# Attention: the inverse norm by logarithm and exponential on ScalarE with one refinement on GpSimd, and the softmax exponential per head with the maximum as its bias

## What was changed

POOL no longer computes s to the power -0.5. ACT computes y = exp(-0.5 ln s) in two activations on 16 columns, and POOL refines it once: rn = (s y y - 3) y, in four small operations, with the first of them ahead of the low part of h, and the addition of the rotation between the second and the third. This rn is -2 times the inverse norm, so the product of q and k carries a factor of 4. The mask and maximum step on DVE therefore scales by -2 and takes the minimum, which leaves -8 times the score; the exponential then has scale -1 and takes the minimum as a bias for each partition, one activation for each head (four of 128 columns instead of one of 512). The subtraction on DVE and its semaphore go. In ACT's order the logarithm and exponential of batch b + 2 stand after the copies of the projections of b + 3 and ahead of the copy of the transposed LO probabilities of b. A call at the start of the phase names one activation table set for both functions.

```diff
--- before.py
+++ after.py
@@ -915,11 +915,12 @@
         ident, mask, wo = r.ident, r.mask, r.wo[:, layer, :, :]
         w_high, w_low = r.wqkv_high[:, layer, :], r.wqkv_low[:, layer, :]
         tcos, tsin = r.tcos[:, layer, :, :], r.tsin[:, layer, :, :]
-        minus_half = kit.sb("minus_half", [N, 16])
+        three = kit.sb("three", [N, 16])
         h_high, h_low = kit.sb("h_high", [D, 2, N], F32R), kit.sb("h_low", [D, 2, N], F32R)
         raw = kit.sb("raw", [N, 2, 2 * INNER])
         sq = kit.sb("sq", [N, 2 * INNER])
         ss, rn = kit.sb("ss", [N, 2, 16]), kit.sb("rn", [N, 2, 16])
+        log, guess, fix = kit.sb("log", [N, 16]), kit.sb("guess", [N, 2, 16]), kit.sb("fix", [N, 16])
         t1, t2 = kit.sb("t1", [N, 2, 2 * INNER]), kit.sb("t2", [N, 2, 2 * INNER])
         qn = kit.sb("qn", [N, 2, 2 * INNER])
         vaug = kit.sb("vaug", [N, AU, HEADS, DH + 1])
@@ -938,14 +939,14 @@
         p_o = kit.ps("p_o", [128, 512])
 
         s_zero, s_one = kit.sem("zero"), kit.sem("one")
-        (s_hh, s_h, s_qk, s_v, s_raw, s_vc, s_sq, s_sum, s_ss, s_t1, s_t2, s_rn, s_add, s_qn, s_Tq, s_Tk, s_Tqc, s_Tkc, s_oT,
-         s_oTc, s_wo, s_xl) = (kit.sem(n) for n in (
-             "hh", "h", "qk", "v", "raw", "vc", "sq", "sum", "ss", "t1", "t2", "rn", "add", "qn", "Tq", "Tk", "Tqc", "Tkc", "oT",
+        (s_hh, s_h, s_qk, s_v, s_raw, s_vc, s_sq, s_sum, s_ss, s_log, s_guess, s_yy, s_yys, s_less, s_t1, s_t2, s_rn, s_add, s_qn, s_Tq, s_Tk,
+         s_Tqc, s_Tkc, s_oT, s_oTc, s_wo, s_xl) = (kit.sem(n) for n in (
+             "hh", "h", "qk", "v", "raw", "vc", "sq", "sum", "ss", "log", "guess", "yy", "yys", "less", "t1", "t2", "rn", "add", "qn", "Tq", "Tk", "Tqc", "Tkc", "oT",
              "oTc", "wo", "xl"))
 
 
-        s_S, s_mx, s_sub, s_P, s_PT, s_PTc, s_O, s_rinv, s_on = (
-            [kit.sem(f"{n}{r}") for r in range(2)] for n in ("S", "mx", "sub", "P", "PT", "PTc", "O", "rinv", "on"))
+        s_S, s_mx, s_P, s_PT, s_PTc, s_O, s_rinv, s_on = (
+            [kit.sem(f"{n}{r}") for r in range(2)] for n in ("S", "mx", "P", "PT", "PTc", "O", "rinv", "on"))
         TURNS = B // AU
         block = ctx.enter_context(nc.Block())
 
@@ -960,18 +961,27 @@
             def normal(b, u):
 
                 u = u % 2
-                wait(pool, s_ss, b + 1)
-                wait(pool, s_qn, b - 1)
-                pool.tensor_tensor(rn[:, u, :], ss[:, u, :], minus_half[:, :], ALU.pow).then_inc(s_rn, 1)
+                wait(pool, s_guess, b + 1)
+                wait(pool, s_rn, b)
+                pool.tensor_tensor(fix[:, :], guess[:, u, :], guess[:, u, :], ALU.mult).then_inc(s_yy, 1)
                 if isinstance(b, int) and b == 0:
                     low_part(b + 2, u)
+                elif exists(b + 2):
+                    low_part(b + 2, u)
+                wait(pool, s_yy, b + 1)
+                pool.tensor_tensor(fix[:, :], fix[:, :], ss[:, u, :], ALU.mult).then_inc(s_yys, 1)
+                if not (isinstance(b, int) and b == 0):
+                    wait(pool, s_t1, b + 1)
+                    wait(pool, s_t2, b + 1)
+                    wait(pool, s_Tk, b - 1)
+                    pool.tensor_tensor(qn[:, u, :], t1[:, u, :], t2[:, u, :], ALU.add).then_inc(s_add, 1)
+                wait(pool, s_yys, b + 1)
+                wait(pool, s_qn, b - 1)
+                pool.tensor_tensor(fix[:, :], fix[:, :], three[:, :], ALU.subtract).then_inc(s_less, 1)
+                wait(pool, s_less, b + 1)
+                pool.tensor_tensor(rn[:, u, :], fix[:, :], guess[:, u, :], ALU.mult).then_inc(s_rn, 1)
+                if isinstance(b, int) and b == 0:
                     return
-                if exists(b + 2):
-                    low_part(b + 2, u)
-                wait(pool, s_t1, b + 1)
-                wait(pool, s_t2, b + 1)
-                wait(pool, s_Tk, b - 1)
-                pool.tensor_tensor(qn[:, u, :], t1[:, u, :], t2[:, u, :], ALU.add).then_inc(s_add, 1)
                 wait(pool, s_rn, b + 1)
                 wait(pool, s_add, b + 1)
                 qv = qn[:, u, :].rearrange("p (g d) -> p g d", g=16)
@@ -979,7 +989,7 @@
 
             low_part(0, 0)
             low_part(1, 1)
-            pool.memset(minus_half[:, :], -0.5).then_inc(s_one, 1)
+            pool.memset(three[:, :], 3.0).then_inc(s_one, 1)
             pool.memset(vaug[:, :, :, DH:DH + 1], 1.0).then_inc(s_one, 1)
             pool.memset(kT[:, :, :, :], 0.0).then_inc(s_zero, 1)
             pool.wait_ge(s_one, 1)
@@ -1133,6 +1143,13 @@
                 wait(act, s_sum, b)
                 act.activation(sq[:, :], raw[:, u % 2, :], ACT.Square).then_inc(s_sq, 1)
 
+            def inverse_root(b, u):
+                wait(act, s_ss, b + 1)
+                act.activation(log[:, :], ss[:, u % 2, :], ACT.Ln).then_inc(s_log, 1)
+                wait(act, s_log, b + 1)
+                wait(act, s_rn, b - 1)
+                act.activation(guess[:, u % 2, :], log[:, :], ACT.Exp, scale=-0.5).then_inc(s_guess, 1)
+
             def copy_qkT(b):
                 wait(act, s_Tq, b + 1)
                 wait(act, s_S[HI], b)
@@ -1144,9 +1161,11 @@
                                    ACT.Copy).then_inc(s_Tkc, 1)
 
             def exp(b, r):
-                wait(act, s_sub[r], b + 1)
+                wait(act, s_mx[r], b + 1)
                 wait(act, s_PT[r], b)
-                act.activation(pr[r][:, :, :], sm[r][:, :, :], ACT.Exp, scale=8.0).then_inc(s_P[r], 1)
+                for j in range(4):
+                    e = act.activation(pr[r][:, j, :], sm[r][:, j, :], ACT.Exp, scale=-1.0, bias=mx[:, r, j:j + 1])
+                e.then_inc(s_P[r], 1)
 
             def copy_pT(b, r):
                 wait(act, s_PT[r], b + 1)
@@ -1158,12 +1177,20 @@
                 wait(act, s_wo, group)
                 act.activation(oT[:, :, u, :], p_v[:, :].rearrange("p (c n) -> p c n", c=4), ACT.Copy).then_inc(s_oTc, 1)
 
+            act.preload_act_table_set("natural_log_exp_and_others")
             act.wait_ge(s_one, 2)
             act.wait_ge(s_zero, 1)
-            for b in range(3):
-                copy_qk(b, b)
-                copy_v(b, b)
-                square(b, b)
+            copy_qk(0, 0)
+            copy_v(0, 0)
+            square(0, 0)
+            copy_qk(1, 1)
+            inverse_root(0, 0)
+            copy_v(1, 1)
+            square(1, 1)
+            copy_qk(2, 2)
+            inverse_root(1, 1)
+            copy_v(2, 2)
+            square(2, 2)
             copy_qkT(0)
 
             def turn(i):
@@ -1178,6 +1205,8 @@
                         copy_qk(b + 3, u + 3)
                         if not after_group(i, u):
                             copy_v(b + 3, u + 3)
+                    if exists(b + 2):
+                        inverse_root(b + 2, u)
                     copy_pT(b, LO)
                     if exists(b + 3):
                         square(b + 3, u + 3)
@@ -1234,18 +1263,12 @@
 
                 wait(dve, s_S[r], b + 1)
                 wait(dve, s_P[r], b)
-                wait(dve, s_sub[r], b)
                 dve.memset(gate[:, r:r + 1], 0.0)
                 for j in range(4):
                     m = dve.tensor_tensor_reduce(out=sm[r][:, j, :], in0=p_s[r][:, 128 * j:128 * j + 128], in1=mask[:, :],
-                                                 scale=1.0, scalar=3 * MASKED, op0=ALU.add, op1=ALU.max,
+                                                 scale=-2.0, scalar=-3 * MASKED, op0=ALU.add, op1=ALU.min,
                                                  accum_out=mx[:, r, j:j + 1])
                 m.then_inc(s_mx[r], 1)
-
-            def below_max(b, r):
-                wait(dve, s_mx[r], b + 1)
-                dve.tensor_tensor(sm[r][:, :, :], sm[r][:, :, :], mx[:, r, :, None].to_broadcast([N, 4, N]),
-                                  ALU.subtract).then_inc(s_sub[r], 1)
 
             ov = p_o[:, 0:4 * (DH + 1)].rearrange("p (c d) -> p c d", c=4)
 
@@ -1296,7 +1319,6 @@
                     masked(b, LO)
                     if exists(b + 4):
                         shifted(b + 4, u)
-                    below_max(b, LO)
                     if after_group(i, u - 1):
                         invert(b - 1, LO)
                         divide(b - 1, LO)
@@ -1312,7 +1334,6 @@
                     if exists(b - 1):
                         divide(b - 1, HI)
                     masked(b, HI)
-                    below_max(b, HI)
                     if after_group(i, u):
                         add_group(i - 1)
                     else:
```

## The computation

```python
qkv = h @ wqkv
q, k, v = jnp.split(qkv, 3, axis=-1)          # to heads of 64
q = l2norm(q) * qs                            # t / clip(norm(t), 1e-12)
k = l2norm(k) * ksc
q, k = rotary_xpos(q, k)
sim = jnp.einsum('bhwid,bhwjd->bhwij', bq * 8.0, bk)
sim = jnp.where(mask, -jnp.finfo(sim.dtype).max, sim)
attn = jax.nn.softmax(sim, axis=-1)
out = jnp.einsum('bhwij,bhwjd->bhwid', attn, bv)
x = x + out @ wo
```

## The kernel as it stood

| | |
|---|---|
| time, median of 3 runs | 1384.2 us (1379.57 to 1384.46) |
| the profiled execution | 1382.68 us, its span 1380.9 us |
| busy in the span | PE 1054.3 us (76%), DVE 966.0 (70%), POOL 906.4 (66%), ACT 641.9 (46%) |
| mean granted clock of TensorE | 0.852 of full speed |

### Its profile

How to read it: one execution, slowest core, us unless ns; L and a number is a source line. 1 busy time by engine, 2 the same in 40 slices (tenths; PEclk the granted TensorE clock), 3 DMA queues, 4 the chain that set the end, 5 groups by cost and what they waited for, 6 DMA issues and landing times. The chain is left out here.

```text
span 1380.9 us, 21125 instructions
## 1 busy us (share of the span) xinstructions
PE 1054.3 (76%) x5601; PEld 818.5 (59%) x5601; DVE 966.0 (70%) x2946; ACT 641.9 (46%) x1121; POOL 906.4 (66%) x618
## 2 busy tenths in 40 slices
PE   5664009995666658999999986996899999987787
PEld 3321009995555546777777764665777777775554
DVE  5997007775444448999899982666999898985465
ACT  2332003442222227667667662435767676673332
POOL 2777763444777748898989870216989889992210
PEclk9555558998555559999999996998999999999899
DMA  9941117773222200000000000000000000000001
GB/s 269 257 128 51 52 43 210 249 246 111 52 53 52 52 18 1 1 0 0 0 0 0 0 1 1 1 0 1 1 1 0 0 0 0 0 0 1 9 23 30
DMA packets 82608, 66.08 MB, mean 48 GB/s; under 512 B 21395, under 2 KB 69757, under 8 KB 82557
## 3 DMA queue, kind: packets, MB, share of 16 engines
q1 hardware_dynamic: 74220, 48.49, 12.4%
q0 software_dynamic: 8192, 16.76, 4.5%
q10 hardware_dynamic: 144, 0.25, 0.1%
HBM read 33.84 MB, written 31.65 MB: 47 GB/s over the span
## 5 line engine op out<-in xcount | busy, mean ns | idle before, releaser
L965 POOL TENSOR_TENSOR at_rn<-at_ss,at_minus_half 128x16 f32<-128x16 f32 x64 | 242.4, 3787 | 58.1 <-DVE at_ss L1211 55.6
L288 POOL DMA_INDIRECT xbuf<-ds_x1tok,ds_dest x128 | 129.1, 1008 | 69.7 <-issue 41.2
L780 POOL DMA_INDIRECT rc_rows<-obuf,r_ix x128 | 123.1, 961 | 49.2 <-issue 38.7
L974 POOL TENSOR_TENSOR at_qn<-at_t 128x1024 f32<-128x1024 f32 x62 | 148.6, 2396 | 0.0
L1033 PE MATMUL at_p_s<-at_kT,at_qT 128*128 128x256 f32 x512 | 137.7, 392 | 8.3 <-ACT at_kT L1143 4.8
L978 POOL TENSOR_TENSOR at_qn<-at_qn,at_rn 128x1024 f32<-128x1024 f32 x62 | 136.0, 2193 | 8.9
L1149 ACT ACTIVATE at_pr<-at_sm 128x512 f32<-128x512 f32 x128 | 80.7, 630 | 125.1 <-DVE at_sm L1247 124.0
L1050 PEld LDWEIGHTS at_p_o<-at_vaug,at_prT 128*128 128x128 f32 x1024 | 129.4, 192 | 14.0 <-ACT at_prT L1154 9.2
L1050 PE MATMUL at_p_o<-at_vaug,at_prT 128*128 128x65 f32 x1024 | 129.9, 270 | 7.4 <-ACT at_prT L1154 4.1
L1240 DVE CUSTOM_DVE_ANT_0 at_sm<-at_p_s,r_mask 128x128 f32<-128x128 f32 x512 | 117.3, 283 | 23.0 <-issue 22.7
L887 ACT ACTIVATE rc_hr<-rc_p_w,r_bias 128x32 f32<-128x32 f32 x128 | 36.8, 287 | 139.5 <-PE rc_p_w L870 139.5
(11 more groups left out here) (217 smaller groups left out, 2715.3 us busy)
## 6 DMA issues: line engine op xcount, KB each, us to landing
xbuf<-ds_zero SPq DMA_DIRECT2D x5, 2048.0 KB, 16.6
ex_xe<-xbuf SPq DMA_DIRECT2D x32, 320.0 KB, 3.1
obuf<-ex_oe SPq DMA_DIRECT2D x32, 320.0 KB, 2.3
ex_we<-in_L_ffn_w SPq DMA_DIRECT2D x96, 64.0 KB, 2.6
ds_xtok<-in_x SPq DMA_DIRECT2D x4, 512.0 KB, 6.2
xbuf<-ds_x1tok,ds_dest POOLq DMA_INDIRECT x128
r_xc<-in_x SPq DMA_DIRECT2D x4, 512.0 KB
rc_rows<-obuf,r_ix POOLq DMA_INDIRECT x128, 2.5
```

The lines of the kernel that those rows point to most:

```text
L288: pool.indirect_dma_start(xbuf, bass.IndirectOffsetOnAxis(ap=dest[:, b, k:k + 1], axis=0), x1tok[:, b, :], None, bounds_check=SLOTS - 1, o ...
L780: pool.indirect_dma_start(rows[:, u, k, :], None, obuf, bass.IndirectOffsetOnAxis(ap=r.ix[:, c, k:k + 1], axis=0)).then_inc(s_g[u], 16)
L965: pool.tensor_tensor(rn[:, u, :], ss[:, u, :], minus_half[:, :], ALU.pow).then_inc(s_rn, 1)
L974: pool.tensor_tensor(qn[:, u, :], t1[:, u, :], t2[:, u, :], ALU.add).then_inc(s_add, 1)
```

## Expected

The prediction took PE's 8.6 us a batch as the floor and ACT's path as setting the pace. 0.2 us a batch there, 0.3 with the smaller gains, made 18 us over 64 batches: 1366 us, range 1341 to 1392.

## On the chip

Change in run time: +0.34%.

The kernel after took 1386.09 us (median, 1383.63 to 1389.43), beside 1380.65 us for the kernel before in the same comparison: a ratio of 1.0034, with a 95% interval of 1.0022 to 1.0047. That is some 4.7 us slower by the ratio and 5.4 between the medians: little, but clear of the noise. The profiled execution has a span of 1387.6 us, at the same mean granted clock of 0.852.

What follows compares the result with a forecast made beforehand.

Steps and rivals of the forecast that it cites:

- PE's busy time is the floor: Attention stage: PE keeps its 8.6 us a batch, so at most 0.8 us times 64, 50 us, can be won.
- DVE and POOL are relieved: Each batch, DVE loses two subtractions of 0.70 us; POOL swaps a 3.79 us power for four operations, about 1 us.
- the path from one exponential to the copy of the transposed LO probabilities: On ACT: exponential 1.26 us earlier, minus 0.6 for logarithm and exponential, minus 0.45 for splitting, leaves 0.2 us a batch.
- the second half of the heads: Expected to shrink a little, as the wait at each group's end: with the 0.2 us, 0.3 us a batch in all.
- The price of the pair: On ACT: 0.25 us for a logarithm or exponential of 16 columns, 0.6 us for both with their own wait.
- The rival named in the prediction: ACT's path loses 0.37 us a batch, 24 us in all, 1408 us; chance of slower by over 0.5%: 0.22.
- The multiplication: Attention stage: 0.3 us a batch over 64 batches, given as 18 us, for a time of 1366 us.

## Looking back

### Why the prediction was wrong

The prediction was 1366 us, 18 us faster, in a range of 1341 to 1392. It was 1386.09 us beside 1380.65, 0.34% slower: inside the range only because the range is wide, since the gain didn't come. The main cause: the change moved the limit of a batch from POOL (9.45 us) to a ring of waits between ACT and PE (9.55 us), in which each waits for the other once a batch, because the new work on ACT lies in that ring. In the steady part of the two attention phases a group of four batches went from 39.83 to 40.18 us. LO and HI are the two sets of four heads; "the pair" is the logarithm and exponential of 16 columns for the inverse norm.

- **That PE's busy time is the floor and at most 50 us can be won.** Nothing contradicts it. In the kernel before and after PE is busy 36 to 37 of 40 us, and the best variant, with one exponential for four heads and no maximum, won 2.2%, some 31 us.
- **That DVE and POOL are relieved.** True as busy time: POOL went from 906.4 to 707.9 us and DVE from 966.0 to 864.2. But the prediction took ACT's path as the one that set the pace before. It was POOL in three batches of four, 9.45 us from one power (the sum of squares to -0.5) to the next with 0.19 idle. So what ACT gained on its own path did not by itself shorten a batch. With the exponential per head alone (no subtraction, the power still on POOL), the kernel took 1372.49 us, a ratio of 0.9928 (0.9902 to 0.9954): without DVE's subtraction beside them POOL's other operations got shorter, its batch took 8.7 us, and the ring of ACT and PE took over at 9.2.
- **That the path from one exponential to the copy of the transposed LO probabilities gains 0.2 us a batch (1.26 - 0.6 - 0.45).** This is the step that failed. The stretch on ACT, from the copy of the transposed HI probabilities to that of the LO ones, was 3.78 us before (711.50 to 715.28) and 3.83 after (712.04 to 715.87). The exponential starts 1.37 us earlier after the first copy, a little more than forecast, and the pair costs 0.36 us and not 0.6. But four short activations took 1.27 us in place of the 1.08 estimated, with 0.29 us and not 0.25 from start to start, and the next instruction starts 1.18 us after their start, where it had been 0.53 us: 0.65 us and not 0.45. Then the copy of v comes 0.40 us later after the copy of q and k than before (1.31 and 0.91 us, 0.31 of it idle), since it must wait for PE's product with v for the HI heads, which reads the same buffer. 1.37 - 0.65 - 0.40 - 0.36 leaves nothing to gain. The Trainium skill, "ScalarE: Activation LUTs", section "What ACT_TABLE_LOAD costs", gives 280 ns plus 0.833 ns a column for an activation whose bias is a pointer, and an overlap of 93 ns: an estimate of 387 ns and 294 ns from start to start for 128 columns; the trace agrees, with 391 ns and 0.29 us.
- **That the second half of the heads would shrink "a little too".** This failed as well, and here the time was lost. The exponential of the HI heads is followed on ACT by nothing but the wait for PE's transposes, so its extra 0.63 us lies in the ring in full, and PE waits 0.74 us for it in each batch without an output projection. The prediction followed only half of the ring and took the other half as a bonus. With all eight short activations made into two, without the maximum, the kernel took 1351.63 us (ratio 0.9775, 0.9743 to 0.9807).
- **The price of the pair.** 0.36 us a batch is small, and in three batches of a group of four it makes 1.08 us, just what the group grows by from 39.10 us (exponential per head alone) to 40.18 (the whole change). Put beside the exponential per head with POOL left as it was, the two small activations brought the time from 0.993 to 1.0049 of before (1.0031 to 1.0067). So, starting from the exponential per head, the whole change is that part's gain, 11 us, and a loss of some 16 us by the pair. Moving the pair behind the square in ACT's order changed nothing (1.0024 against 1.0034).
- **The rival named in the prediction** (short activations at 0.34 us, the pair at 0.9 us, 1408 us) was right that ACT's own order decides. But it put the loss on the LO stretch, which grew by 0.05 us and not 0.37, and its prices were too high: 0.29 us from start to start and 0.36 us for the pair.
- **The multiplication.** 0.3 us times 64 batches is 19 us and not 18. And the 9.4 us hold for three batches of four: a group of four took 39.83 us, 9.96 a batch.

The sum of the parts isn't the whole. With the inverse norm by logarithm and exponential alone, the subtraction and the single exponential of 512 columns kept, the kernel was 4.0% slower (1.0356 to 1.0444), a loss of 54 us that is not there with both parts. In it DVE's subtraction runs into POOL's addition and takes 2.13 us instead of 0.68. The whole change has no subtraction to be held up. No run took the collision alone away, so that it is the whole of the 54 us rests on the rows: in 200 us of attention the subtraction's mean was 1.39 us against 0.70 in the kernel before, which is 5.5 us for the eight of a group, and a group grew by 3.4 us. The fourth batch of a group, with the output projection, takes what three batches leave of it, some 11.5 us before and after, with PE busy nearly throughout; what decides there was not tried either. Nor was what happens at the end of a phase: in the profiled executions its last two groups took 6.2 us more for both phases together, in the first phase at a granted clock of 0.96 and 0.79 in place of 1.00 and 0.83; its start took 3.1 us less, and the steady groups account for 3.4 us.

### What to carry to other kernels

Before work is moved from a busy engine to an idle one, follow the whole ring of waits that a period closes, through both halves, and ask how much of the receiving engine's time lies in it: ACT was busy 27.6 of 40 us and looked free, yet 0.36 us more a batch in its order came out in full in the pace. Split a long activation into short ones only where nobody waits behind it, for each short one adds time of its own: four of 128 columns took 1.27 us where one of 512 took 0.63. And try the parts of a change one by one: here one part was worth keeping (0.993 of the time before) and the other, alone (1.040) or beside it (1.003), was not. Don't multiply a pace by the number of groups and take the agreement as proof: 0.35 us times 16 groups gives 5.6 us, close to the result, but only ten intervals grew by that, and the ends moved by as much.

### What the runs showed of the hardware

- A VectorE subtraction of 128x512 with both inputs in SBUF took 0.68 us alone and 2.13 us when it started inside a GpSimd addition of 128x1024; started 0.28 us before the end of GpSimd's power of 128x16, it took 0.69. Two VectorE products of 128x512 with both inputs in SBUF, wholly inside that power of 3.8 us, took 1.26 us together, as they did without it. The other way round, GpSimd's scaling took 1.90 us alone and 2.31 beside the subtraction.
- An exponential with a bias from SBUF took 391 ns for 128 columns and followed the one ahead by 0.29 us; one of 512 columns without such a bias took 630 ns. A logarithm or exponential of 16 columns took 0.21 to 0.22 us, and the dependent pair delayed what follows by 0.36 us. With a common table set no table load stood between them; the attention phases of either kernel have two table loads, of 1.28 us each, one a layer.
- GpSimd's power of 16 columns took 3.8 us; a multiplication or subtraction of the same 16 columns took 0.22 us, and 0.67 us at the place where a VectorE subtraction ran beside it. The first of the four, a square, took 0.46 us in the mean.
